# Two forms of a reciprocal in an FRFT and convolution kernel, chosen by the step of the channel

### What is the reference?

```python
Y = _frft2d(_gn(x).astype(jnp.complex64), alpha, alpha)
out = jnp.concatenate([jnp.abs(Y), jnp.angle(Y) / PI], axis=1)
x = x + jnp.einsum('oc,bchw->bohw', w, out)
x = x + conv5x5(_gn(x), weight)        # written with fft2 and reflect padding
```

### Which lines change?

A channel m takes the old form where its step m + 3 lies ahead of the convolution (m + 3 < 61), has mixing, or lies after the last channel's (m + 3 >= 128). The 35 other channels (58 to 66, 83 to 98, 115 to 124) take a full reciprocal: POOL adds the denominator, DVE takes the reciprocal of all 128 x 512 elements in place, and POOL multiplies it by the real part. The product of the halves and the crosswise product are left out for these channels.

```diff
--- before.py
+++ after.py
@@ -152,6 +152,9 @@
         def mix_bank(u):
             return 0 if u > ALONE and u % 2 else 4
 
+        def halved(m):
+            return m + 3 < CONV or bool(units_at(m + 3)) or m + 3 >= NCH
+
         def stat2_at(n, first):
             b, r = divmod(n - STAT2 - first, C)
             return b if r == 0 and 0 <= b < B else None
@@ -353,14 +356,19 @@
             def quotient(m):
                 d = sq[:, m % 2, 0]
                 pool.wait_ge(S["rec_done"], m + 1)
+                if not halved(m):
+                    G.tensor_tensor(pol[:, m % 4, :, 1, :], trf[:, m % 4, :, 0, :], d, ALU.mult).then_inc(S["u_done"], 1)
+                    return
                 G.tensor_tensor(sq[:, m % 2, 1], rec[:, m % 2:m % 2 + 1, :].to_broadcast([P, 2, W]), d[:, ::-1, :], ALU.mult)\
                     .then_inc(S["q_done"], 1)
-                pool.wait_ge(S["q_done"], m + 1)
+                pool.wait_ge(S["q_done"], sum(halved(i) for i in range(m + 1)))
                 G.tensor_tensor(pol[:, m % 4, :, 1, :], trf[:, m % 4, :, 0, :], sq[:, m % 2, 1], ALU.mult).then_inc(S["u_done"], 1)
 
             def denominator(m):
                 pool.wait_ge(S["r_done"], m + 1)
                 G.tensor_tensor(sq[:, m % 2, 0], sq[:, m % 2, 1], pol[:, m % 4, :, 0, :], ALU.add).then_inc(S["d_done"], 1)
+                if not halved(m):
+                    return
                 pool.wait_ge(S["d_done"], m + 1)
                 G.tensor_tensor(rec[:, m % 2], sq[:, m % 2, 0, 0], sq[:, m % 2, 0, 1], ALU.mult).then_inc(S["p_done"], 1)
 
@@ -713,7 +721,11 @@
                 V.tensor_tensor(trf[:, m % 4, :, :, W - 1:EW - 1:-1], ev, od, ALU.subtract).then_inc(S["y_free"], 1)
 
             def reciprocal(m):
-                dve.wait_ge(S["p_done"], m + 1)
+                if not halved(m):
+                    dve.wait_ge(S["d_done"], m + 1)
+                    V.reciprocal(sq[:, m % 2, 0], sq[:, m % 2, 0]).then_inc(S["rec_done"], 1)
+                    return
+                dve.wait_ge(S["p_done"], sum(halved(i) for i in range(m + 1)))
                 V.reciprocal(rec[:, m % 2], rec[:, m % 2]).then_inc(S["rec_done"], 1)
 
             def sum_of_squares(m):
```

### Where does the old version spend its time?

One profiled execution on the slowest core, in us unless ns is written; L12 is line 12 of the kernel. 1 busy time (PEld: TensorE's weight loads), 2 busy tenths in 40 slices (PEclk: granted clock), 3 DMA queues, 4 the chain that ended last, 5 costly groups with the idle time before them and its releaser, 6 DMA issues.

```text
span 1884.3 us, 25145 instructions
## 1 busy us (share of the span) xinstructions
PE 1704.8 (90%) x8352; PEld 867.2 (46%) x8352; DVE 1376.0 (73%) x2025; ACT 1296.9 (69%) x1768; POOL 1362.7 (72%) x1062
## 2 busy tenths in 40 slices
PE   2989989888886699999999898999999899999998
PEld 1434434354453355455555454555555444444443
DVE  7677777888888899787889999687888754443111
ACT  1588888887676788777678888677778882224442
POOL 1477777777766899777778999777788994336653
PEclk8999999999998899999999999999999999999999
DMA  3122222378752335677743336677732359964332
GB/s 113 34 90 88 91 90 90 120 251 276 258 193 83 95 118 202 236 244 248 254 142 114 118 118 219 220 248 259 248 120 82 108 171 362 336 232 132 116 117 84
DMA packets 225488, 316.57 MB, mean 168 GB/s; under 512 B 17776, under 2 KB 159312, under 8 KB 225360
## 3 DMA queue, kind: packets, MB, share of 16 engines
q1 hardware_dynamic: 225360, 314.96, 49.1%
HBM read 179.77 MB, written 134.74 MB: 167 GB/s over the span
## 4 chain that ended last, share of the span: by engine, by line
PE 57%; DVE 20%; ACT 8%; POOL 8%; issue 7%; DMA 0%; ACTq 0%; SPq 0%; DVEq 0%
PE psum L965 26%; PE psum L910 12%; PE psum L921 9%; PE psum L944 8%; ACT L472 2%; DVE Z L700 2%; DVE trf L706 2%; DVE pol L725 2%; ACT Z L447 2%; DVE fold L695 2%; DVE fold L696 2%; DVE bst L544 2%; ACT sq L461 1%; POOL conv_in L347 1%; POOL pol L359 1%
## 5 line engine op out<-in xcount | busy, mean ns | idle before, releaser
L965 PE MATMUL psum<-conv_in,convw 128*128 128x512 f16 x2880 | 642.0, 379 | 7.9 <-DVE outs L748 5.5
L965 PEld LDWEIGHTS psum<-conv_in,convw 128*128 128x128 f16 x2880 | 277.5, 97 | 367.3 <-issue 35.4
L921 PE MATMUL psum<-Grow,split 128*128 128x512 f16 x1536 | 378.2, 399 | 51.0 <-DVE Z L700 43.4
L944 PE MATMUL psum<-Gcol,Z 128*128 128x254 f16 (+1 forms) x2208 | 278.3, 273 | 4.7 <-issue 4.7
L910 PE MATMUL psum<-arena,mixw 128*128 128x512 f32 x512 | 249.4, 616 | 34.1 <-issue 34.1
L491 ACT ACTIVATE outs<-psum,gn 128x512 f32<-128x512 f32 x128 | 99.6, 778 | 257.9 <-PE psum L965 187.4
L347 POOL TENSOR_TENSOR conv_in<-x1t,conv_in 128x1560 f16<-128x1560 f32 x64 | 205.6, 3212 | 84.4 <-ACT conv_in L485 84.4
L921 PEld LDWEIGHTS psum<-Grow,split 128*128 128x128 f16 x1536 | 153.6, 104 | 244.7 <-issue 92.0
L363 POOL TENSOR_TENSOR sq<-sq,pol 128x512 f32<-128x512 f32 x128 | 173.4, 1354 | 125.7 <-ACT sq L468 125.6
L461 ACT ACTIVATE sq<-trf 128x512 f32<-128x512 f32 x256 | 147.2, 623 | 149.9 <-DVE trf L713 97.1
L944 PEld LDWEIGHTS psum<-Gcol,Z 128*128 128x128 f16 x2208 | 215.6, 98 | 70.4 <-issue 37.4
(11 more groups left out here) (158 smaller groups left out, 2407.3 us busy)
## 6 DMA issues: line engine op xcount, KB each, us to landing
pol_dram<-pol SPq DMA_DIRECT2D x128, 512.0 KB, 2.9
arena<-pol_dram SPq DMA_DIRECT2D x128, 512.0 KB, 5.5
x1t<-x_dram SPq DMA_DIRECT2D x64, 640.0 KB, 4.7
raw<-x SPq DMA_DIRECT2D x64, 512.0 KB, 4.3
arena<-x SPq DMA_DIRECT2D x128, 256.0 KB, 5.3
x_dram<-arena SPq DMA_DIRECT2D x256, 128.0 KB, 2.8
out<-outs SPq DMA_DIRECT2D x256, 128.0 KB, 2.4
Zmid<-Z SPq DMA_DIRECT2D x184, 2.0 KB
```

The source lines that it names most:

```text
L921: ins = T.matmul(psum[:, f, :], split[:, k, xt, f, c, kb, :], Grow[:, gt, kb].rearrange("p i r -> p (i r)"), start=(kb, xt, gt) == terms[0 ...
L944: ins = T.matmul(dst, Z[:, m % 2, f, zt, ri, P * j:P * j + P], Gcol[:, gt, c0:c0 + 2 * w], start=(ri, zt, gt) == terms[0], stop=f == 1 and ...
L965: ins = T.matmul(psum[:, 5 + n, :], convw[:, b % 2, wt, (0, 2, 1)[n], kx, :], conv_in[:, k % 2, xt, blocks, 4 - kx:4 - kx + W], start=(kx, ...
```

### How long did it take before?

| | |
|---|---|
| time, median of 3 runs | 1886.77 us (1885.92 to 1888.38) |
| profiled execution | 1886.26 us, span 1884.3 us |
| PE busy | 1704.8 us (90%) |
| DVE busy | 1376.0 us (73%) |
| ACT busy | 1296.9 us (69%) |
| POOL busy | 1362.7 us (72%) |
| chain that ended last | PE 57%, DVE 20%, ACT 8%, POOL 8%, issue 7% |

### What was expected?

DVE was to bound changed steps at about 11.6 us, close to PE's 11.2; 17 us gained in some 29 steps, about 10 us lost in some 6, net 7 us faster: 1880 us, range 1864 to 1900 us (8 in 10).

### Did it help?

Run time stayed within half a per cent, down by 0.36%.

The changed kernel takes 1881.12 us (median of 6 runs, 1876.44 to 1882.48); the kernel before takes 1887.32 us beside it (6 runs). The ratio is 0.9964, with a 95% interval of 0.9953 to 0.9975: about 6.8 us faster, with 4.7 to 8.9 in the interval (the two medians differ by 6.2). The profiled execution took 1880.94 us.

The account below looks back on a forecast made before the run.

Parts of the forecast that it names:

- Sizes of the pieces: In each of 35 convolution steps without mixing: POOL loses about 2.2 us of products, DVE's reciprocal grows about 1.74 us.
- a part of the longer reciprocal lies where DVE waited anyway: In changed steps, a fold beginning later waits less for POOL's subtraction, hiding part of the 1.74 us.
- the other half of this step: In changed steps, 2.2 us less work on POOL leaves fewer waits inside DVE's instructions.
- The rival: Folds wait as before, DVE limits at 13.0 us, 35 steps lose 0.8 us each; near 1905 us; slower by over 0.2%: 0.30.
- A gain of 0.6 us in some 29 steps, 17 us together: Changed steps outside second normalisation and weights: from 12.2 us to DVE's about 11.6 us a step.
- PE's 11.2 us as the near floor: In changed steps PE is busy 11.2 us each, and DVE at about 11.6 us comes close to it.
- A loss of 10 us where DVE prepares the second normalisation and the weights: In some 6 steps DVE works back to back, so the reciprocal costs its full 1.74 us, about 10 us together.

### Why was the prediction right in its total and wrong in its places?

**The main cause.** The change takes POOL out of the limit of the steps with convolution alone, and puts DVE there. POOL's relief alone, with DVE's reciprocal left short, made the kernel 28.7 us faster (0.9848); with the relief in place, the longer reciprocal gave back 21.9 us of that, and 6.8 us stayed (0.9964). The forecast was 1880 us, 7 us faster; the kernel took 1881.12.

**Sizes of the pieces: right.** I counted 1.74 us more for DVE and 2.2 us less for POOL in each of the 35 steps. The reciprocal went from 1.74 to 3.33 us. POOL's busy time in eight plain steps (steps 61 to 68, with convolution and without mixing or second normalisation) went from 89.67 to 70.61 us, 2.4 us a step.

**That a part of the longer reciprocal lies where DVE waited anyway: right with POOL's old work, hardly in the plain steps of the changed kernel.** With all of POOL's old work kept, the longer reciprocals cost 9.1 us (1.0048) for 56 us of work. In those eight steps they grew by 12.8 us and DVE's busy time by 8.7, and the folds of the input, with the copy of 8 elements in front of them, fell from 22.84 to 20.31 us. With POOL relieved, the same 12.8 us raised DVE's busy time by 12.2 (77.75 to 89.99), and folds and copy fell only from 22.88 to 21.91: much of the wait moved from the two folds (19.5 us before, 12.0 in the changed kernel) to the copy (4.0 and 10.6). What made room was the other half of this step, that less of POOL leaves fewer waits. The relief with the reciprocal left short took DVE's busy time from 83.90 to 77.75 us. Of these 6.1 us 3.9 came from the small operations of the first normalisation on two elements a lane (10.19 to 6.29 us), which last 0.16 us when they run free and up to 1.2 us when held. The rival, in which the folds wait as before and the kernel ends at 1905 us, did not come: even without the relief it took 1898.59.

One row was misread: in the trace before, a fold of 3.70 us was taken to end with POOL's subtraction beside it. It ended 0.55 us behind it (1061.10 and 1060.55 us), nearly the 0.68 us that a free fold takes.

The Trainium skill, "SBUF — State Buffer", section "Who interferes with whom", says that a VectorE instruction with two inputs in SBUF contends with a GpSimd instruction that reads SBUF, that the port pair which they share is an exclusive lock, and that a VectorE instruction with at most one SBUF input, outside the two-port modes, does not contend. The traces here agree: with the full form in every second step only, a fold of two SBUF inputs took 0.68 us ahead of POOL's subtraction and 3.63 us beside it. In the changed kernel the low half of Z, with one of its two inputs in PSUM, took 1.21 to 1.23 us in every step from 61 on, and the full reciprocal 3.29 to 3.35 us in all 35 places. The copy of 8 elements has one input, took 0.11 us at its shortest there and 2.92 us beside the subtraction; whether it runs in a two-port mode no run here shows.

**A gain of 0.6 us in some 29 steps, 17 us together: wrong.** The step of 11.6 us came out (184.86 us in 16 inner plain steps, 11.55 each). What I set it against, 12.2 us, was the mean of a stretch in which five steps also carry the second normalisation and the weights, at 12.9 us each. The plain steps took 11.52 us before (184.32 us in the same 16). The relief alone took these 16 to 171.98 us, the longer reciprocal alone to 187.96. There POOL's limit was exchanged for DVE's at the same length.

**PE's 11.2 us as the near floor: wrong.** That was a mean over both kinds of steps again: PE was busy for 57.77 us in the five normalisation steps (11.6 each) and for 87.20 in eight plain ones (10.9). With POOL relieved and DVE's reciprocal short, eight plain steps took 86.76 us with PE busy for 86.49: PE's work is 10.8 us a step.

**A loss of 10 us where DVE prepares the second normalisation and the weights: wrong.** The inner steps of these two stretches (86 to 90 and 118 to 122) took 64.72 and 63.12 us before, 64.54 and 62.28 after. What I put at nothing there was POOL's relief. With POOL's old work kept, the longer reciprocals did cost 8.6 us in these ten steps (69.36 and 67.10 us); the relief with the reciprocal left short gave 7.3 (61.05 and 59.51); both together came out near zero. DVE's dense time held waits here too: with POOL relieved and the reciprocal short its busy time in the two stretches fell from 116.48 to 109.62 us, and in the changed kernel the reciprocals are 16.0 us longer than before and DVE's busy time only 3.3. The 0.8 us of the second stretch are not shown to be a gain: with the old form there, and a granted clock of 1.00 instead of 0.97, it took 61.99 us.

So two errors, 17 us too much gain and 10 us of loss that did not come, left a sum close to the truth, and that is luck. Most of the 7 us come from a few steps at the ends of the stretches and after the weights (1.1 us in each of 69 and 101, 1.2 in 91, 2.7 in 123). At 69 and 101 the reason was shown: POOL is relieved and the next reciprocal is short again; with the reciprocal short everywhere these steps take the same 12.3 us. For 123 the traces show what held it. Before, POOL was busy for 13.51 of 13.74 us, DVE stood idle for 2.01 us until POOL's product of the halves, and that product (0.72 us) and the crosswise one (1.25) lay in the chain ahead of the folds; after, PE was busy for 10.87 of 11.02 us. No run takes this step by itself.

**Price and relief do not fall into the same step.** A plain step with the fold and POOL's long subtraction takes 13 to 15 us, the next about 9. Before the change DVE stood idle in the short one, waiting for ScalarE's half of Z (2.08 us in step 68). With the full form in every second step only, so that its longer reciprocal lies in the short steps and the relief in the long ones, the kernel was 12.8 us faster (0.9932), and eight plain steps took 87.23 us. With the other half, the reciprocal in the long steps, the same eight took 92.56, no gain. This half gained 6.2 us as a whole (0.9967), of which the trace puts 3.5 into the ten normalisation steps (64.72 to 62.39 us and 63.12 to 61.98); its profiled execution took 1884.3 us, 3.5 us above the median of its runs, so the rest is not located. Normalisation steps do not alternate as plain ones do (11.6, 14.1, 11.5, 12.5 and 15.1 us in 86 to 90 before). That the second half helps there, and the first lost 0.9 us in 86 to 90, was not foreseen and is not explained.

### What carries over to other kernels?

When work moves from one full engine to another, price both sides step by step: a mean over a stretch with two kinds of steps made 0.6 us of gain out of none. Busy time that holds waits is not work; ask which waits the change takes away before a dense engine is called the limit. When a change has a price and a relief, price each of them alone in every kind of step: here a loss was forecast where the relief paid for it. And where a pipeline's steps alternate, put the added work into the step in which its engine stands idle: in the plain steps here that made half of the channels give nearly twice the gain of all.

### What was not expected of the hardware?

- The reciprocal goes by its elements: 1.69 to 1.75 us for 256 a lane, 3.29 to 3.35 for 512, 6.4 to 6.8 ns each, and it was never longer beside POOL, while operations on 2 elements a lane took up to 1.24 us and a copy of 8 took 2.92 beside it.
- Taking turns lengthens POOL too: its subtraction of 1560 elements took 3.15 us where DVE's copy waited for it, and 3.67 us where the first fold had started 0.02 us ahead.
